# Constant key rows by DMA, value tiles of 16 columns, and a reordered prologue

## The edit

- The constant rows of the keys, three in each half, come by two DMAs from a small tile that GpSimd fills; its two memsets of 32 rows each are gone.
- A value tile has 16 columns for each head instead of 32 (8 values, 8 ones), so its fill is a third as large; it comes after GpSimd's other constants. The output bank is zeroed once, as half of its rows are no longer written.
- The raw weights are staged in the upper halves of `arena_v` and `arena_q`, no longer in the tile of the probabilities.
- VectorE normalises chunk 0 after the statistics of two chunks instead of four; ScalarE and VectorE split chunk 0 ahead of chunk 1. Queries and keys of chunk 0 are stacked before the parts of chunk 1 are stored.
- The ternary weights are made in five parts inside the steps of the units 0 and 1, and TensorE multiplies them in two jobs in units 1 and 2.

```diff
-        vaug = arena_v[:, :].rearrange("p (j h e) -> p j h e", j=TILES, h=HEADS)
+        vaug = arena_v[:, 0:4096].rearrange("p (j h e) -> p j h e", j=TILES, h=HEADS)
+        stage_v = arena_v[:, 4096:8192].rearrange("p (s n t) -> p s n t", s=2, n=4)
+        stage_q = arena_q[:, 4096:8192]
...
+        pad_rows = c_rep[0:3, 0:S // 2]
...
+        PREP_AT = ((1, 1), (2, 1))
+        TERNARY_AT = ((0, 1), (0, 3), (1, 0), (1, 1), (1, 3))
         jobs = []
...
                 jobs += [("project", u // QUADS - 1)] * (j == 3 and u > 0 and u % QUADS == 0)
+                jobs += [("prep", n) for n, at in enumerate(PREP_AT) if at == (u, j)]
         jobs += [("out", UNITS - 1), ("project", CHUNKS - 1)]
...
                         sp.dma_start(w_qkvo[:, n, :], a[f"L0_attn_{w}"]).then_inc(wqkv_in, 16)
+            sp.wait_ge(pad_set, 1)
+            for par in range(2):
+                r = HALF * par + ROWS
+                rows = pad_rows.bitcast(BF16).rearrange("p (a t) -> p a t", a=1)
+                sp.dma_start(ks[r:r + 3, :, :], rows.to_broadcast([3, 8, S])).then_inc(pads, 16)
...
             sp.wait_ge(parts_stored[0], 32)
-            sp.wait_ge(pads, 2)
             stack_q(0)
+            stack_k(0)
             store_parts(1)
-            stack_k(0)
             sp.wait_ge(parts_stored[1], 32)
...
+            nc.gpsimd.memset(pad_rows, two_ones).then_inc(pad_set, 1)
...
                                     pattern=[[-1, P]], channel_multiplier=1).then_inc(consts, 1)
-            nc.gpsimd.memset(vaug[:, :, :, DK:], 1.0).then_inc(consts, 1)
-            pool.wait_ge(consts, 15)
-            nc.gpsimd.memset(arena_k[32:64, :], two_ones).then_inc(pads, 1)
-            pool.wait_ge(pads, 1)
-            nc.gpsimd.memset(arena_k[96:P, :], two_ones).then_inc(pads, 1)
-            pool.wait_ge(pads, 2)
...
+            nc.gpsimd.memset(vaug[:, :, :, DK:], 1.0).then_inc(ones_set, 1)
             for u, (c, quad) in enumerate(unit):
...
                 ins.then_inc(prep_pe, 1)
+            b6 = slot(6)
+            mm(b6[0:RANK, 0:D], fbT[:, :], w_v[:, :], start=True, stop=True)
+            mm(b6[0:LR, P:2 * P], ldT[:, :], d_aux[:, :], start=True, stop=True,
+               skip_group_check=True).then_inc(prep_pe, 1)
             qkv(3)
-            b6 = slot(6)
-            pe.wait_ge(prep_dve, 2)
-            for m in range(HT):
-                ins = mm(b6[:, P * m:P * (m + 1)], tern_pj[:, P * m:P * (m + 1)], centre[:, :], start=(m == 0),
-                         stop=(m == HT - 1), skip_group_check=True)
-            ins.then_inc(prep_pe, 1)
             b7 = slot(7)
-            mm(b7[0:RANK, 0:D], fbT[:, :], w_v[:, :], start=True, stop=True)
-            mm(b7[0:LR, P:2 * P], ldT[:, :], d_aux[:, :], start=True, stop=True,
-               skip_group_check=True).then_inc(prep_pe, 1)
+            pe.wait_ge(prep_act, 7)
+            mm(b7[0:UDIM, 0:D], luT[:, :], r1[:, :], start=True, stop=True).then_inc(prep_pe, 1)
             b8 = slot(8)
             pe.wait_ge(prep_act, 8)
-            mm(b8[0:UDIM, 0:D], luT[:, :], r1[:, :], start=True, stop=True).then_inc(prep_pe, 1)
-            b9 = slot(9)
-            pe.wait_ge(prep_dve, 3)
-            for m in range(HT):
-                mm(b9[:, P * m:P * (m + 1)], tern_fc[:, m, :], ident[:, :], start=(m == 0), stop=False,
-                   skip_group_check=True)
-                ins = mm(b9[:, P * m:P * (m + 1)], q1[:, :], uT[:, P * m:P * (m + 1)], start=False,
-                         stop=(m == HT - 1), skip_group_check=True)
-            ins.then_inc(prep_pe, 1)
-            b10 = slot(10)
-            pe.wait_ge(prep_act, 9)
-            mm(b10[:, 0:D], w_l[:, :], centre[:, :], start=True, stop=False)
-            mm(b10[:, 0:D], r2[:, :], uaT[:, :], start=False, stop=True).then_inc(prep_pe, 1)
+            mm(b8[:, 0:D], w_l[:, :], centre[:, :], start=True, stop=False)
+            mm(b8[:, 0:D], r2[:, :], uaT[:, :], start=False, stop=True).then_inc(prep_pe, 1)
...
             pe.wait_ge(prep_act, PREP_SLOTS)
-            pe.wait_ge(consts, 15)
-            pe.wait_ge(pads, 2)
+            pe.wait_ge(consts, 14)
+            pe.wait_ge(pads, 32)
+            pe.wait_ge(ones_set, 1)
...
                 for n in range(4):
-                    ins = mm(pv_ps[32 * n:32 * n + 32, lo:hi], vaug[:, j, 4 * quad + n, :],
+                    ins = mm(pv_ps[32 * n:32 * n + 16, lo:hi], vaug[:, j, 4 * quad + n, :],
                              probs[:, s % 3, n, lo:hi], start=(j == 0 and part == 0),
...
+            def prepare(n):
+                pe.wait_ge(prep_dve, 2 + n)
+                slot_free("prep", n)
+                b = job_banks("prep", n)[:, 0, :]
+                for m in range(HT):
+                    cols = slice(P * m, P * (m + 1))
+                    if n == 0:
+                        ins = mm(b[:, cols], tern_pj[:, cols], centre[:, :], start=(m == 0), stop=(m == HT - 1),
+                                 skip_group_check=True)
+                    else:
+                        mm(b[:, cols], tern_fc[:, m, :], ident[:, :], start=(m == 0), stop=False, skip_group_check=True)
+                        ins = mm(b[:, cols], q1[:, :], uT[:, cols], start=False, stop=(m == HT - 1),
+                                 skip_group_check=True)
+                ins.then_inc(prep_pe, 1)
...
                         project_out(u // QUADS - 1)
+                    for n, at in enumerate(PREP_AT):
+                        if at == (u, j):
+                            prepare(n)
             for parts_left in weigh_at[2 * STEPS:]:
...
             take_qkv(0)
+            middle_parts(0)
             take_qkv(1)
-            middle_parts(0)
...
                 took(f(tapT[:, 2 * g:2 * g + 2, :].rearrange("p k d -> p (k d)"), prep_bank(4 + g), ACT.Copy))
+            act.wait_ge(prep_pe, 7)
+            f(q1[:, :], prep_bank(6)[0:RANK, 0:D], ACT.Copy, scale=gate[0:RANK, 0:1])
+            took(f(r1[:, :], prep_bank(6)[0:LR, P:2 * P], ACT.Copy))
             take_qkv(3)
-            act.wait_ge(prep_pe, 7)
-            took(f(pjT[:, :, :].rearrange("p m e -> p (m e)"), prep_bank(6), ACT.Copy))
             act.wait_ge(prep_pe, 8)
-            f(q1[:, :], prep_bank(7)[0:RANK, 0:D], ACT.Copy, scale=gate[0:RANK, 0:1])
-            took(f(r1[:, :], prep_bank(7)[0:LR, P:2 * P], ACT.Copy))
-            act.wait_ge(prep_pe, 9)
-            took(f(r2[:, :], prep_bank(8)[0:UDIM, 0:D], ACT.Copy))
+            took(f(r2[:, :], prep_bank(7)[0:UDIM, 0:D], ACT.Copy))
             middle_parts(2)
             middle_parts(3)
-            act.wait_ge(prep_pe, 10)
-            took(f(fcT[:, :], prep_bank(9), ACT.Copy))
-            act.wait_ge(prep_pe, 11)
-            took(f(wlT[:, :], prep_bank(10)[:, 0:D], ACT.Copy))
+            act.wait_ge(prep_pe, 9)
+            took(f(wlT[:, :], prep_bank(8)[:, 0:D], ACT.Copy))
+            def take_prep(n):
+                act.wait_ge(prep_pe, PREP_SLOTS + n + 1)
+                dst = fcT[:, :] if n else pjT[:, :, :].rearrange("p m e -> p (m e)")
+                took(f(dst, job_banks("prep", n)[:, 0, :], ACT.Copy))
...
+            v.memset(pv_ps, 0.0).then_inc(eps_set, 1)
             v.memset(eps_col[:, :], EPS).then_inc(eps_set, 1)
...
-            for c in range(CHUNKS):
+            def first_stats(c):
                 dve.wait_ge(x_in[c], 16)
                 pre_stats(0, c)
+            first_stats(0)
+            first_stats(1)
             pre_norm(0, 0, 0)
+            first_stats(2)
+            first_stats(3)
             pre_norm(0, 0, 1)
             residual(0)
+            low_parts(0)
             pre_norm(0, 0, 2)
-            low_parts(0)
-            residual(1)
-
-
             dve.wait_ge(weights_in, 16 * N_WEIGHTS)
...
             ins.then_inc(prep_dve, 1)
+            residual(1)
             low_parts(1)
             pre_norm(0, 0, 3)
-
...
+            residual(2)
+            low_parts(2)
+            residual(3)
+            low_parts(3)
+            def ternary_scales():
...
-            ternary(tern_pj[:, :], w_pj[:, :], HT).then_inc(prep_dve, 1)
-            dve.wait_ge(prep_dve, 2)
-            for m in range(HT):
-                ins = ternary(tern_fc[:, m, :], w_fc[:, m, :], m)
-                if m < HT - 1:
-                    chained(ins)
-            ins.then_inc(prep_dve, 1)
-            dve.wait_ge(act_step, 1)
-            dve.wait_ge(prep_act, 2)
-            v.tensor_scalar(neg_ag[:, :], neg_ag[:, :], -1.0, None, ALU.mult)
-            chained(v.tensor_scalar(neg_a[:, :, :], neg_a[:, :, :], -1.0, None, ALU.mult))
-            v.tensor_reduce(a_max[:, :], neg_a[:, :, :], AX.X, ALU.max).then_inc(prep_dve, 1)
-            residual(2)
-            low_parts(2)
-            residual(3)
-            low_parts(3)
-
+            def ternary_part(n):
+                if n == 0:
+                    ternary_scales()
+                    ternary(tern_pj[:, :], w_pj[:, :], HT).then_inc(prep_dve, 1)
```

(86 more changed lines are left out.)

## What the kernel has to compute

```python
x = x + layernorm(attention(layernorm(x)))     # 16 heads of 8, causal, 2048 rows of 128
x = x + layernorm(bitlinear_ffn(layernorm(x))) # ternary weights, 128 -> 512 -> 128
x = x + layernorm(mamba(layernorm(x)))         # 256 channels, 16 states, a scan over 2048 steps
x = x + layernorm(lora_linear(layernorm(x)))   # 128 -> 128

def bitlinear(x, w):
    scale = max(mean(abs(w), axis=1), 1e-5)
    tern = clip(round(w / scale), -1, 1)
    return x @ ((w + (tern - w)) * scale).T
```

## Where the time went without the edit

| | |
|---|---|
| median time, 3 runs | 915.85 us (914.66 to 922.54) |
| profiled execution, its time | 918.38 us |
| profiled execution, its span | 916.7 us |
| TensorE matmul busy | 708.0 us, 77% |
| VectorE busy | 720.3 us, 79% |
| ScalarE busy | 522.0 us, 57% |
| GpSimd busy | 338.7 us, 37% |
| mean granted clock of TensorE | 0.85 |

### Profiler output for the unedited kernel

How to read it: one execution, slowest core, us unless ns; L and a number is a source line. 1 busy time by engine, 2 the same in 40 slices (tenths; PEclk the granted TensorE clock), 3 DMA queues, 4 the chain that set the end, 5 groups by cost and what they waited for, 6 DMA issues and landing times.

```text
span 916.7 us, 15979 instructions
## 1 busy us (share of the span) xinstructions
PE 708.0 (77%) x5896; PEld 274.8 (30%) x5896; DVE 720.3 (79%) x1031; ACT 522.0 (57%) x1188; POOL 338.7 (37%) x333
## 2 busy tenths in 40 slices
PE   0677788898999998999999788885666666667654
PEld 0443333333332333223333445542111221211212
DVE  7578877898899798998960254667999999999981
ACT  1522546776878787888889444454333453643533
POOL 9200222111011003011010411001989988988981
PEclk9955979999999899999989998876677777777775
DMA  4162123200200000000000000000000000000000
GB/s 114 48 113 48 47 27 81 27 2 6 33 2 2 2 1 3 2 2 2 2 2 2 1 4 23 27 26 26 0 1 0 1 1 12 1 13 0 1 12 13
DMA packets 20884, 16.71 MB, mean 18 GB/s; under 512 B 3983, under 2 KB 19524, under 8 KB 20804
## 3 DMA queue, kind: packets, MB, share of 16 engines
q1 hardware_dynamic: 20804, 15.67, 7.9%
HBM read 11.01 MB, written 4.46 MB: 17 GB/s over the span
## 4 chain that ended last, share of the span: by engine, by line
PE 38%; DVE 36%; issue 9%; ACT 7%; POOL 6%; DMA 2%; SPq 1%; DVEq 0%; ACTq 0%
DVE maxcol L1437 21%; PE bank L764 9%; DVE arena_v L1673 7%; PE bank L746 5%; PE bank L727 4%; PE bank L863 3%; PE bank L907 3%; POOL arena_v L546 2%; DVE arena_v L1524 2%; POOL arena_v L565 2%; PE bank L842 2%; DVE xn L1330 2%; DMA split_parts<-parts 2%; ACT probs L1202 1%; PE bank L733 1%
## 5 line engine op out<-in xcount | busy, mean ns | idle before, releaser
L1437 DVE TENSOR_REDUCE maxcol<-bank 128x2 f32<-128x1024 f32 (+3 forms) x320 | 322.7, 1060 | 48.4 <-PE bank L733 28.7
L1202 ACT ACTIVATE probs<-bank 128x512 f32<-128x512 f32 (+3 forms) x640 | 300.4, 536 | 86.4 <-PE bank L746 80.0
L531 POOL TENSOR_SCALAR_AFFINE_SELECT probs<-probs 128x256 f32<-128x256 f32 x128 | 52.0, 406 | 416.1 <-ACT probs L1202 415.9
L764 PE MATMUL bank<-probs,arena_v 128*32 128x256 f32 (+3 forms) x2560 | 189.9, 376 | 0.5 <-POOL probs L531 0.5
L907 PE MATMUL bank<-arena_k,sel 32*128 32x512 f32 x512 | 104.1, 867 | 91.7 <-DVE arena_v L1524 87.7
L1673 DVE TENSOR_TENSOR_SCAN arena_v<-bank,carry,arena_v 128x512 f32<-128x512 f32 x128 | 156.8, 1266 | 5.9 <-POOL arena_v L546 5.1
L565 POOL TENSOR_TENSOR arena_v<-arena_v,c_rep 128x1024 f32<-128x1024 f32 x63 | 148.1, 2351 | 18.7 <-DVE arena_v L1673 15.0
L1280 ACT ACTIVATE bank<-bank,neg_ag 128x512 f32<-128x512 f32 x128 | 79.2, 657 | 129.4 <-PE bank L907 129.3
L746 PE MATMUL bank<-arena_q,arena_k 51*128 51x512 bf16 (+3 forms) x640 | 132.5, 368 | 7.1 <-ACT probs L1202 7.0
L727 PE MATMUL bank<-arena_k,arena_q 48*128 48x512 bf16 (+3 forms) x640 | 123.2, 369 | 18.6 <-DVE maxcol L1437 15.3
L546 POOL TENSOR_SCALAR arena_v<-arena_v 128x1024 f32<-128x1024 f32 x64 | 67.3, 1052 | 81.0 <-DVE arena_v L1524 75.7
(11 more groups left out here) (219 smaller groups left out, 699.1 us busy)
## 6 DMA issues: line engine op xcount, KB each, us to landing
split_parts<-parts SPq DMA_DIRECT2D x8, 384.0 KB, 3.6
arena_q<-split_parts SPq DMA_DIRECT2D x48, 64.0 KB
arena_k<-split_parts SPq DMA_DIRECT2D x48, 64.0 KB
x<-in_L_attn_x SPq DMA_DIRECT2D x4, 256.0 KB, 3.2
arena_q<-maxT SPq DMA_DIRECT2D x64, 3.0 KB
parts<-bc_rows SPq DMA_DIRECT2D x4, 256.0 KB
c_rep<-bc_rows SPq DMA_DIRECT2D x4, 256.0 KB
out_x<-x SPq DMA_DIRECT2D x4, 256.0 KB, 2.3
```

What stands on the lines that cost most here:

```text
L764: ins = mm(pv_ps[32 * n:32 * n + 32, lo:hi], vaug[:, j, 4 * quad + n, :], probs[:, s % 3, n, lo:hi], start=(j == 0 and part == 0), stop=(j ...
L1202: f(probs[:, s_ % 3, n, q0:CW], st_bank[(4 * s_ + n) % 3][:, q0:CW], ACT.Exp, scale=DK ** -0.5).then_inc(exp_done, 1)
L1437: v.tensor_reduce(maxcol[:, w_ % 2, i, 2 * m:2 * m + 2, g], job_banks("piece", gp)[:, :, 0:w], AX.X, ALU.max).then_inc(scores_max, 1)
```

## On the chip

The edit cost 0.97% of the run time.

| | before | changed | ratio (95% interval) |
|---|---|---|---|
| median, first comparison | 916.93 us | 926.34 us | 1.0097 (1.0053 to 1.0141) |
| median, second comparison | 919.71 us | 921.33 us | 1.0017 (0.9980 to 1.0054) |
| profiled execution of the first, its time | 918.38 us | 929.01 us | |
| its span | 916.7 us | 927.3 us | |

The change does not make the kernel faster. In the first comparison it is 9.4 us slower, in the second 1.6 us, which its interval does not tell from no change; its executions spread from 914.6 to 931.7 us.

The account below looks back on a forecast made before the run. The time before the first score matmul was taken as the bound, held by GpSimd's memsets and the landing of chunk 1's store. 915.85 - 18 + 9 = 907 us, between 900 and 913.

Parts of the forecast that it names:

- the payback: First attention units: moved ternary work costs 8 us between the maxima, the moved matmuls 1 us; 9 us in all.
- the gain at the start: Time before the first score matmul: it starts near 49 us instead of 67.21, a gain of 18 us.
- The head of the prologue: Without both memsets, chunk 0 is normalised near 9 to 10 us, stored near 18, landed near 22 instead of 41.
- Landing of chunk 1's store: Prologue: behind 24 stacking transfers of 16 us, the store takes 4 us and lands near 42 us instead of 56.1.
- From the landing to the scores: End of the prologue: first scores follow the store's landing after 7 us instead of 11, without ternary matmuls between.
- The slower side: Store only some 8 us earlier, moved work paid fully (12 and 4 us) plus stalls: about 924 us; over 1% slower, 0.07.
- Value tiles of 16 columns: Value matmuls in the attention: narrower tiles leave the streamed columns alone, so 0 us.

Follow-up runs that it names:

- first comparison: The kernel with the whole change against the kernel before: 926.34 us beside 916.93, ratio 1.0097.
- second comparison: The same changed kernel, nothing altered, measured again against the kernel before: 921.33 us beside 919.71, ratio 1.0017.

## Review

### Why the prediction was wrong

The prediction was 907 us, from a start 18 us earlier and 9 us paid back; it came out at 926.34 us beside 916.93, and at 921.33 beside 919.71. The main cause is that the moved ternary work costs 18.2 us in the first attention units, more than the head start of 8.9 to 11.6 us. From the first turned maxima to the fourth unit's output the kernel before takes 65.6 us and the changed one 83.8, in both of its traces. With the ternary work alone put back into the prologue it is 65.7 us, and the kernel takes 911.3 us, beside 919.9 for the kernel before. The forecast missed by two steps of about the same size: the payback was 9 us too small, and the gain at the start 6.4 to 9.1 us too large.

- **The head of the prologue: right for the normalisation, late for the store.** Without GpSimd's two memsets of about 7 us each, VectorE normalised chunk 0 by 8.9 us instead of 24.3. The forecast had 9 to 10. With only the memsets replaced it is 11.8 us; the rest goes with the later fill of the value tile and the earlier normalisation. The parts were ready at 20.3 us and stored at 22.5, not near 18, because SyncE was still issuing the 22 weight loads; they landed near 26.7, not 22. The two new DMAs of key rows are part of that: behind them the weight loads were all issued at 22.5 us instead of 15.7.
- **Landing of chunk 1's store: a step that failed, mis-sized.** The prediction named the 24 stacking transfers ahead of it and put its landing near 42 us, 20 us after chunk 0's. It landed at 51.9 and, in the second trace, 49.3. Of this error 4.6 to 4.8 us come from chunk 0's late store. The rest is that transfers and store together took 25.2 and 22.5 us instead of 20: the transfers moved 70 to 86 GB/s in the first trace where 94 was assumed, and 84 to 95 in the second, and the store was itself held back among them. With only the old order of store and keys the first scores start at 45.8 us instead of 58.3, and the kernel takes 911.1 us. With the key rows alone it takes 907.7 us, and with the keys also stacked first 916.1. So the new order costs 10.6 to 12.5 us at the first score and 8.4 us of the time, most of the 12.2 us that the key rows by DMA gave (919.9 - 907.7).
- **From the landing to the scores: about right.** 7 us were said, 6.4 measured (58.3 - 51.9).
- **The payback: the step that failed and decided the sign.** The prediction took VectorE's 12.8 busy of 15 us as leaving slack for a part of its 11.5 us, and TensorE's jobs as 1 us. VectorE's work ran 12.9 us and cost 9.7 where 8 was said, which is near. TensorE's two jobs cost 8.3 us where 1 was said. They run 2.05 and 5.8 us, since the granted clock is 0.50 there, that is 1.2 GHz; the second took 5.8 us at 0.50 before the change too. And while TensorE works on them no scores come, so VectorE idles 6.3 us at once. Most of VectorE's slack and TensorE's are the same gaps seen from two sides: each engine waits there for the other.
- **The slower side was described but left out of the range.** The start that comes "only some 8 us earlier" and the moved work paid "in full" are what happened, at 926 us where 924 was named and 913 was the upper bound. That the figures agree so well is partly luck: 12 us were named for VectorE and 4 for TensorE, 9.7 and 8.3 were measured.
- **Value tiles of 16 columns: 0 was forecast for the matmuls, and they kept their length** (376 and 373 ns; the weight loads went from 111 to 96). Yet after the fourth output the three profiled kernels with 32 columns need 774.7 us each, and four of the five profiles with 16 columns 769.5 to 770.0. In the attention, from the fourth output to the sixteenth, it is 365.7 to 365.8 us with 32 columns and 361.0 to 363.9 in those four. So a part of the 5 us is won where the value tiles are used; no run isolates it, so its cause stays open. The fifth, the changed kernel's first trace, needs 776.0 us at a mean granted clock of 0.834 against 0.845 in its second. These 6 us too lie in the attention (367.6 against 361.1 us), where from 250 to 350 us the granted clock was 0.95 against 1.00. Why it was lower is open as well. Of the 7.8 us between the two comparisons (+9.4 and +1.6), 5.0 are the changed kernel's medians and 2.8 those of the kernel before.

### What to carry to other kernels

VectorE's ternary work ran in the shadow of a transfer and was nearly free there: put back into the prologue it moved the first score from 58.3 to 58.8 us. Before moving such work, ask what it will stand in series with. Where two engines hand each other buffers in turn, 80% busy on each is little slack: here 12.9 us of work on VectorE cost 9.7 us, and 7.9 us on TensorE, at half its clock, cost 8.3. When a chain begins earlier, follow every transfer that now begins earlier too, and issue first the one that an engine waits for; here a change of one line in SyncE's order cost 8.4 of the 12.2 us that the two memsets had given.

### What the runs showed that was not expected

- The same stacking transfers (64 KB each, to 8 partitions) moved 66 to 160 GB/s in different executions, all while the DMA engines were shown about 0.55 to 0.58 busy. In the five profiles with 24 of them ahead, the store of chunk 1 landed 13.0 to 16.4 us after SyncE began to issue it; in the three with twelve ahead, 6.2 to 10.8 us after. What sets the rate is open.
- SyncE's own issues stretch when transfers pile up: in the changed kernel about 0.35 us each for the first twenty, then up to 0.8 us, and 3.58 us for the two stores behind them.
- A GpSimd memset holds back VectorE's normalisation for its whole length: 7.03 us for one instruction of 0.34 us. It did not hold back VectorE's statistics: four of them took 0.87 us under the 5.22 us fill of the value tile, as they did in the changed kernel without it.
